# Delta stage: one 96 column product a head and batch for keys and queries, and half of the turns as transposes

**Profiler page.** The page is one execution under the profiler, slowest core; times in us unless marked ns, Lnnn a source line. Parts: engine busy times, 40 slices in busy tenths (PEclk is TensorE's granted clock), DMA queues, the critical chain, the costliest instruction groups (busy, mean ns, idle before and its releaser), DMA issues.

```text
span 2410.1 us, 66168 instructions
## 1 busy us (share of the span) xinstructions
PE 2135.2 (89%) x27363; PEld 1757.5 (73%) x27363; DVE 1562.5 (65%) x3426; ACT 1267.1 (53%) x3517; POOL 974.4 (40%) x1119
## 2 busy tenths in 40 slices
PE   5899999999989999739995999999985489999997
PEld 4688888888867888628984666666654368888986
DVE  5877667776535666466753766656741467899896
ACT  4645555455226776405552766667541145566664
POOL 3344334432324443325875434211145527433334
PEclk9999999999999999859998999999866689999998
DMA  4010101011012000023434000000013346667674
GB/s 142 29 37 12 38 29 38 12 38 63 9 48 72 19 19 20 21 78 93 122 76 91 2 2 2 2 29 2 2 53 108 132 126 198 173 165 189 164 173 92
DMA packets 115724, 163.88 MB, mean 68 GB/s; under 512 B 31968, under 2 KB 92000, under 8 KB 114016
## 3 DMA queue, kind: packets, MB, share of 16 engines
q1 hardware_dynamic: 89024, 119.27, 15.9%
q0 software_dynamic: 26400, 40.39, 8.5%
HBM read 116.39 MB, written 43.23 MB: 66 GB/s over the span
## 4 chain that ended last, share of the span: by engine, by line
PE 66%; DVE 14%; issue 7%; ACT 4%; POOL 4%; another core or an unknown queue 3%; DMA 1%; SPq 0%; POOLq 0%; DVEq 0%; ACTq 0%
PE bank L3110 11%; PE bank L1935 7%; PE bank L834 4%; PE bank L1522 4%; PE bank L924 3%; PE bank L934 3%; PE bank L938 2%; PE bank L1603 2%; DVE f_Y L3273 2%; DVE a_acc L1037 2%; PE bank L2342 2%; PE bank L2771 1%; PE bank L1587 1%; PE bank L2715 1%
## 5 line engine op out<-in xcount | busy, mean ns | idle before, releaser
L3353 POOL DMA_INDIRECT out<-f_Y,f_id x98 | 164.5, 1678 | 260.4 <-DVE f_Y L3273 168.4
L1037 DVE SCALAR_TENSOR_TENSOR a_acc<-a_praw,a_convw,a_acc 128x256 f32<-128x256 f32 x345 | 196.7, 576 | 10.0 <-ACT a_acc L1182 1.8
L3110 PE MATMUL bank<-f_exT,f_wp 128*128 128x512 f32 (+1 forms) x840 | 181.8, 364 | 3.9 <-DVE f_Hp L3254 2.4
L3110 PEld LDWEIGHTS bank<-f_exT,f_wp 128*128 128x128 f32 x840 | 140.1, 190 | 27.8 <-DVE f_Hp L3254 3.7
L1120 DVE COPY_PREDICATED wa<-masks,bank 128x512 f32<-128x512 uint8 x128 | 93.5, 733 | 101.9 <-PE bank L938 101.7
L501 POOL DMA_INDIRECT blocks<-wa,wd x128 | 127.7, 998 | 56.0 <-issue 39.1
L834 PE MATMUL bank<-XT,wa 128*128 128x256 f32 x512 | 146.8, 416 | 0.0
L304 POOL TENSOR_SCALAR rs<-mv 128x2 f32<-128x2 f32 x42 | 10.6, 252 | 311.6 <-DVE mv L285 311.0
L1748 POOL TENSOR_TENSOR b_P<-b_P,b_rec 128x616 f32<-128x616 f32 x64 | 77.6, 1213 | 117.1 <-DVE b_rec L1657 117.1
L3273 DVE SCALAR_TENSOR_TENSOR f_Y<-bank,f_wsel,f_Y 128x256 f32<-128x256 f32 x294 | 122.6, 476 | 0.6 <-PE bank L3110 0.3
L3309 ACT ACTIVATE f_G<-bank 128x512 f32<-128x512 f32 (+1 forms) x124 | 66.5, 536 | 104.2 <-PE bank L3110 76.6
(11 more groups left out here) (474 smaller groups left out, 6293.6 us busy)
## 6 DMA issues: line engine op xcount, KB each, us to landing
wa<-in_f_w SPq DMA_DIRECT2D x118, 384.0 KB
wa<-in_c_w SPq DMA_DIRECT2D x64, 256.0 KB, 3.4
f_ex<-blocks SPq DMA_DIRECT2D x20, 584.0 KB
wb<-grown SPq DMA_DIRECT2D x4, 1536.0 KB, 7.8
a_KQg<-grown SPq DMA_DIRECT2D x4, 1536.0 KB, 7.5
a_E<-decays SPq DMA_DIRECT2D x16, 256.0 KB, 4.2
f_ex<-blocks SPq DMA_DIRECT2D x9, 292.0 KB
X<-in_x SPq DMA_DIRECT2D x4, 512.0 KB, 5.3
```

The costliest lines, as they stand in the source:

```text
L1037: i = v.e.scalar_tensor_tensor(A_, praw[:, c, :, j:j + BT_], convw[:, c, j:j + 1], A_, ALU.mult, ALU.add)
L3110: i = t.e.matmul(out_, lhsT[x], rhs[y], start=n == 0 and first, stop=n == 2 and last_, skip_group_check=True)
L3353: g.e.indirect_dma_start(out_rows, bass.IndirectOffsetOnAxis(ido[t % 4][:, m:m + 1], 0), Y[t % 2][:, m, :], None, bounds_check=B * T - 1, ...
```

**Old kernel.**

| what | before |
|---|---|
| time, median of 3 runs (lowest to highest) | 2407.38 us (2407.3 to 2412.76) |
| span of the profiled execution | 2410.1 us |
| TensorE (PE) busy | 2135.2 us, 89% |
| VectorE (DVE) busy | 1562.5 us, 65% |
| ScalarE (ACT) busy | 1267.1 us, 53% |
| mean granted TensorE clock | 0.930 |

**Task.**

```python
q = l2norm(short_conv(x @ Wq, wq_conv).reshape(B, T, H, DK))
k = l2norm(short_conv(x @ Wk, wk_conv).reshape(B, T, NH, H, DK))     # NH = 2
v = short_conv(x @ Wv, wv_conv).reshape(B, T, NH, H, DV)
def step(S, x):
    q_t, k_t, v_t, b_t, g_t = x
    S = S * jnp.exp(g_t)[..., None, None]
    for i in range(NH):
        ki, vi, bi = (k_t[:, i], v_t[:, i], b_t[:, i])
        kv = jnp.einsum('bhk,bhkv->bhv', ki, S)
        S = S + bi[..., None, None] * jnp.einsum('bhk,bhv->bhkv', ki, vi - kv)
    o_t = jnp.einsum('bhk,bhkv->bhv', q_t, S)
    return (S, o_t)
```

**Change tried.** In the arrays of keys and queries, the 192 columns of a head are put in another order: queries of batch 0, keys of batch 0, keys of batch 1, queries of batch 1. So each batch has its keys and queries side by side, and "kq" issues one product of 96 columns where there were two. In the bank the key part of both batches lies at columns 32 to 95, and the query part at 0 (batch 0) or 96 (batch 1); its eviction into `btm` is therefore split in two instructions of 64 partitions. In "xi" the four products of batch 0 become transposes, and those of batch 1 stay products. What writes and reads the arrays follows the new order.

```diff
@@ -565,8 +565,11 @@
             acc = t_("acc", [P, 3, B, BT_])
             KQ = [place("wb", CB, H, B * (R + CT)), t_("KQ1", [P, CB, H, B * (R + CT)])]
             KQg = [place("wb", CB, H, B * (R + CT)), t_("KQg1", [P, CB, H, B * (R + CT)])]
-            keys = lambda x, cc, h, b: x[:, cc, h, b * R:(b + 1) * R]
-            asks = lambda x, cc, h, b: x[:, cc, h, B * R + b * CT:B * R + (b + 1) * CT]
+            all_keys = slice(CT, CT + B * R)
+            keys = lambda x, cc, h, b: x[:, cc, h, CT + b * R:CT + (b + 1) * R]
+            asks = lambda x, cc, h, b: x[:, cc, h, b * (CT + B * R):b * (CT + B * R) + CT]
+            keys_asks = lambda x, cc, h, b: x[:, cc, h, b * (CT + R):(b + 1) * (CT + R)]
+            ends = lambda ap: ap.rearrange("p u (x t) -> p u x t", t=CT)[:, :, 0:2 * B + 2:2 * B + 1]
             Vv = [place("wb", NH, CB, B, R), place("wb", NH, CB, B, R)]
             E = [t_(f"E{i}", [P, CB, H, R]) for i in range(2)]
             kn = [t_(f"kn{i}", [P, CB, H, DK]) for i in range(2)]
@@ -874,7 +877,7 @@
                         t.wait_ge(silu_done.sem, silu_done.at[n, 3 * H - 1])
                         free(t, *s)
                         for h in range(H):
-                            i = t.e.transpose(heads(b.ap, DK)[:, h, :], KQ[n % 2][:, cc, h, 0:B * R], ident)
+                            i = t.e.transpose(heads(b.ap, DK)[:, h, :], KQ[n % 2][:, cc, h, all_keys], ident)
                         i.then_inc(b.filled, 1)
                     elif what == "qn":
                         n = s[1]
@@ -900,11 +903,8 @@
                         free(t, *s)
                         for h in range(H):
                             for bb in range(B):
-                                t.e.matmul(heads(b.ap)[both(bb), h, :], keys(KQ[n % 2], cc, h, bb), keys(KQ[n % 2], cc, h, bb),
-                                           start=True, stop=True, tile_position=(0, bb * R), skip_group_check=True)
-                            for bb in range(B):
-                                i = t.e.matmul(heads(b.ap[:, H * R:], CT)[both(bb), h, :], keys(KQ[n % 2], cc, h, bb),
-                                               asks(KQ[n % 2], cc, h, bb), start=True, stop=True, tile_position=(0, bb * R),
+                                i = t.e.matmul(heads(b.ap, P)[both(bb), h, bb * CT:bb * CT + CT + R], keys(KQ[n % 2], cc, h, bb),
+                                               keys_asks(KQ[n % 2], cc, h, bb), start=True, stop=True, tile_position=(0, bb * R),
                                                skip_group_check=True)
                         i.then_inc(b.filled, 1)
                     elif what == "xi":
@@ -913,8 +913,12 @@
                         free(t, *s)
                         for h in range(H):
                             for bb in range(B):
-                                i = t.e.matmul(heads(b.ap)[both(bb), h, :], nt[c % 2][both(bb), h, :], block[both(bb), :],
-                                               start=True, stop=True, tile_position=(bb * R, bb * R), skip_group_check=True)
+                                if bb == 0:
+                                    t.e.transpose(heads(b.ap)[both(0), h, :], nt[c % 2][both(0), h, :], ident[both(0), both(0)],
+                                                  tile_position=(0, 0))
+                                else:
+                                    i = t.e.matmul(heads(b.ap)[both(1), h, :], nt[c % 2][both(1), h, :], block[both(1), :],
+                                                   start=True, stop=True, tile_position=(R, R), skip_group_check=True)
                         i.then_inc(b.filled, 1)
                     elif what == "Y":
                         _, c, l = s
@@ -1101,10 +1105,14 @@
                         n, cc = c // CB, c % CB
                         v.wait_ge(e_ready.sem, e_ready.at[n,])
                         filled(v, *s)
-                        v.e.tensor_tensor(nt[c % 2], heads(b.ap), E[n % 2][:, cc], ALU.mult)
-                        v.e.tensor_tensor(btm[c % 3][:], heads(b.ap[:, H * R:], CT),
-                                          E[n % 2][:, cc].rearrange("p h (t i) -> p h i t", i=NH)[:, :, 1, :],
-                                          ALU.mult).then_inc(b.emptied, 1)
+                        v.e.tensor_tensor(nt[c % 2], heads(b.ap, P)[:, :, CT:CT + R], E[n % 2][:, cc], ALU.mult)
+                        for bb in range(B):
+                            i = v.e.tensor_tensor(btm[c % 3][both(bb)], heads(b.ap, P)[both(bb), :, bb * (P - CT):bb * (P - CT) + CT],
+                                                  E[n % 2][both(bb), cc].rearrange("p h (t i) -> p h i t", i=NH)[:, :, 1, :], ALU.mult)
+                            if bb == 0:
+                                v.step(i)
+                        i.then_inc(b.emptied, 1)
+                        v.settle()
                         emptied(v, *s)
                     elif what == "xi":
                         c = s[1]
@@ -1184,9 +1192,9 @@
                         _, n, j = s
                         acc_ = acc_of(n, j).rearrange("p b (c t) -> p c b t", c=CB)
                         if j < H:
-                            dst = KQ[n % 2][:, :, j, B * R:].rearrange("p c (b t) -> p c b t", b=B)
+                            dst = ends(KQ[n % 2][:, :, j, :])
                         elif j < H + NH * H:
-                            dst = KQ[n % 2][:, :, (j - H) % H, 0:B * R].rearrange("p c (b t i) -> p c b t i", b=B, i=NH)[:, :, :, :, (j - H) // H]
+                            dst = KQ[n % 2][:, :, (j - H) % H, all_keys].rearrange("p c (b t i) -> p c b t i", b=B, i=NH)[:, :, :, :, (j - H) // H]
                         else:
                             q = j - H - NH * H
                             dst = Vv[n % 2][:, q % 2].rearrange("p c b (t i) -> p c b t i", i=NH)[:, :, :, :, q // 2]
@@ -1219,8 +1227,8 @@
                     elif what == "rows":
                         filled(c, *s)
                         gr = b.ap[:, 0:P].rearrange("p (b r) -> p b r", b=B)
-                        c.e.activation(eGT[:, 0:B * R], b.ap[:, 0:P], ACT.Exp)
-                        c.e.activation(eGT[:, B * R:].rearrange("p (b t) -> p b t", b=B),
+                        c.e.activation(eGT[:, all_keys], b.ap[:, 0:P], ACT.Exp)
+                        c.e.activation(ends(eGT[:, :].unsqueeze(1))[:, 0],
                                        gr.rearrange("p b (t i) -> p b i t", i=NH)[:, :, 0, :], ACT.Exp)
                         c.e.activation(GT[:, :, :], gr, ACT.Copy).then_inc(b.emptied, 1)
                     elif what == "kt":
@@ -1249,7 +1257,7 @@
                         if n:
                             filled(c, "qn", n - 1)
                         for cc in range(CB):
-                            q = KQ[n % 2][:, cc, :, B * R:].rearrange("p h (b t) -> p h b t", b=B)
+                            q = ends(KQ[n % 2][:, cc, :, :])
                             i = c.e.activation(qsq[:, cc // 2, :, :, cc % 2 * CT:(cc % 2 + 1) * CT], q, ACT.Square)
                         i.then_inc(q_squared.sem, 1)
                     elif what == "Y":
```

**Outcome.** The kernel now needs 0.87% more time.

| what | before | after |
|---|---|---|
| median of 13 runs (lowest to highest) | 2407.38 us (2387.36 to 2416.85) | 2427.27 us (2414.11 to 2442.32) |
| span of the profiled execution | 2410.1 us | 2430.6 us |
| mean granted TensorE clock | 0.930 | 0.930 |
| PE records | 27363 | 26723 |

The change made the kernel slower: the ratio after to before is 1.0087, 95% interval 1.0064 to 1.011, which is 20.9 us of 2407.38 (15 to 26 us); the medians alone differ by 19.9 us. TensorE has 640 records fewer and is busy for longer, 2166.2 us after 2135.2 us, at the same mean clock.

The account below looks back on a forecast made before the run. The prediction took TensorE to set the pace in the delta stage and summed 2407.4 - 6.4 (keys and queries) - 0.8 (turns) + 1.0 (VectorE) = 2401.2 us. It forecast 2401 us, range 2394 to 2408 us.

Parts of the forecast that it names:

- the turns save 0.8 us: In the delta stage's turns, four transposes remove four of 16 records, at most 3.8 us; 0.8 us counted as saved.
- The rival named: Delta stage: transposes between products stop halves overlapping, 6 us, and longer VectorE chain adds 5 us: 2411 us; no chance given.
- Keys and queries: In the delta stage's key and query products, one pair of 96 columns saves 0.05 us a head, 6.4 us in all.
- VectorE: The delta stage's query eviction becomes two, some 9 us more of VectorE, which has slack; 1 us charged.
- one stretch of 60 us: Profiled stretch of the delta stage, TensorE busy for 59.19 us, VectorE for 42.12 us; taken to show TensorE sets the pace.

**Why the prediction was wrong.**

**The main cause.** The turns alternate between transposes in one quarter of TensorE's array and products in another. Each run of transposes between products costs 0.26 us to enter and leave, and there are four a chunk in 32 chunks. A chunk's eight turns took 0.56 us as products, 1.71 us in the alternating order of the change, 1.21 us with two runs of transposes and 0.94 us with one. With the transposes put alone into the kernel before, it became 1.26% slower (30 us); with the 96 column products alone it became 0.34% faster (8 us). The whole change measured 0.87% slower, 2427.27 us.

**The sum.** A chunk lost 1.24 us around its turns: their own 1.15 us, and 0.09 us in the step ahead, whose 64 by 64 products began 0.56 us before the first transpose where they had begun 0.47 us before the first product. From the three orders, (1.71 - 0.94) / 3 = 0.257 us a run of transposes, so four runs cost 1.03 us. In a run of their kind six more records of products took 0.34 us, so a product of two records takes 0.114 us; two more transposes took 0.11 us, 0.055 us each. Eight products without overlap would take 0.91 us; alternating between the two quarters, a step of eight took 0.47 us, so the overlap was worth 0.44 us (with all of one batch's products ahead of the other's, and no transpose, 0.28 us of it were lost). The four transposes save 4 x (0.114 - 0.055) = 0.24 us. 1.03 + 0.44 - 0.24 = 1.23 us.

**The step that failed: the turns save 0.8 us.** The prediction counted records, 12 in place of 16, and then took the overlap of the two batches' products as given: the other quarter of the array would set the end as before. The row that it read showed 16 records of one kind and one shape, which says nothing of a mix. The term was minus 0.8 us in the sum; the steps show plus 37 us, and 3 us more in the step ahead.

**The rival named was right in kind and much too small.** It held that transposes between products stop the overlap, for 0.2 us a chunk, and with 5 us for VectorE it came to 2411 us. The lost overlap is worth 0.44 us by the sum above; the cost of the changes themselves, 1.03 us, was left out, and so the range ended at 2408 us. The kernel before had no row of alternating kinds in the stage, but it had a hint: a step of 64 by 64 products began 0.47 us before the next step of the same shape (304.72 to 305.19 us) but 0.56 us before a step of full-array products (305.19 to 305.75 us). A change of shape was not free there. At 0.09 us each, the eight changes a chunk, in and out of four runs, would have been 0.7 us, an estimate that already turns the forecast around.

**A change of tile shape costs the same.** With no transpose, and the products of batch 0 in halves of 64 by 32 between products of 64 by 64, the turns took 1.96 us and the kernel was 1.2% slower than before. The last half began 0.15 us before the product behind it, as the last transpose of a run did. The Trainium skill, "TensorEngine Tiling (Array Packing)", section "Key Properties", states that changing the tiling mode, and not just the tile, drains TensorE; these 1.96 us agree. The same page, in "Gotcha 2: Feature Incompatibilities", has column tiling and the transpose mode for fp32 exclude each other. That would make each transpose here such a change; the runs show the cost of one but not how the array carries it out.

**Keys and queries: right, a little under.** The prediction fitted the times of products of 64 and 32 columns, 0.14 and 0.10 us a pair, to 0.18 or 0.19 us for 96 columns, and had 0.2 us a chunk, 6.4 us. Measured were 1.06 us before and 0.81 us after, 0.25 us a chunk, 8 us in all, and the kernel with this part alone was 8.2 us faster (2.9 to 13.5 us).

**VectorE: the size was right, its effect was not separated.** Two evictions of 284 ns in place of one of 281 ns add 9.2 us to VectorE. The prediction charged 1 us of it. The kernel with these evictions and no transposes gained 8.2 us where TensorE's steps show 8 us, so no cost of them is seen, but the interval leaves room for a few us.

**Part of the loss was hidden, at the end of the stage.** 32 us in TensorE's steps became 21 us. The prediction took one stretch of 60 us, 59.19 us of them busy, for the whole stage; from the first turns to the last, TensorE was busy for 578.1 of 601.5 us, 96%. In the 25 chunks that have projections between their steps the stretch grew by 20.9 us and idle time hardly changed (13.7 to 12.9 us). The last five chunks together took 85.3 us before and 84.4 us after, with idle time down from 6.3 to 2.4 us and the granted clock at 0.98 after 0.96. The 25 chunks' steps would make 25 us; their granted clock was 0.99 after 0.98, which may be the difference and isn't shown to be.

**What to carry to other kernels.**

In this kernel small products that share the array overlapped only while they were of one kind and one tile shape; a transpose or another shape between them cost about a quarter of a microsecond there and back, more than twice the 0.114 us of a 64 by 64 fp32 product. Count changes of kind before counting records, and if transposes must stand among tiled products, put all of them in one run; here the eight products without any transpose were faster still. Joining two products with the same stationary operand into a wider one is a gain of its own: judge and keep the two parts of such a change apart.

**What the runs showed of the hardware.**

- In a run of its kind a 64 by 64 fp32 transpose took 0.055 us, and a product by an identity 0.114 us in one quarter of the array. But eight products that alternate between two quarters took 0.56 us with the change to the full array behind them, less than any mix with transposes (0.94 us at best).
- From the last record of one kind or tile shape to the first of the next it was 0.15 us, where records of one kind are 0.06 us apart, for transposes and for a change between 64 by 32 and 64 by 64 tiles alike.
- The order of independent products matters without any transpose: one batch after the other took 0.84 us, in turn 0.56 us. A part of the overlap is left even then.
- The time of stages that a change doesn't touch varies: what followed the delta stage's last turns took 1737.5 us in the kernel before and 1743.0 us in the kernel with the transposes grouped, with the same code there. A small change is better read from the stage that it touches.
